# Feed-forward attention of a decoder layer: the masked keys written by ScalarE, the normalised rows by POOL, and their turn moved behind the transposed probabilities

## The chip, the cores and the metric

The kernel runs on one core of a Trainium2 chip. The metric is the device time of one execution in microseconds (us). The engines are PE (TensorE, matrix products), DVE (VectorE), ACT (ScalarE), POOL (GpSimd) and SP (SyncE, which issues the DMAs). PE alone writes to PSUM, which has eight banks; POOL cannot read it.

## What is computed

A decoder layer for 32 sequences of 56 tokens of width 128: an attention with a gated, triangular transformation of queries and keys; a cross attention to 1500 context rows for each sequence; and a feed-forward block that is itself a small transformer layer, with an attention of 16 heads of width 8 and eight experts of which each token takes two. Each of the three ends in a residual sum and a layer norm. The change is in the attention inside the feed-forward block:

```
h = _layernorm(x, ln1_g, ln1_b)
qkv = h @ w_qkv + b_qkv
q, k, v = jnp.split(qkv, 3, axis=-1)
...
scores = jnp.einsum('bqhd,bkhd->bhqk', q, k) / np.sqrt(DK)
attn = jax.nn.softmax(scores, axis=-1)
o = jnp.einsum('bhqk,bkhd->bqhd', attn, v).reshape(B, S, D)
x = x + o @ w_o + b_o
h = _layernorm(x, ln2_g, ln2_b).reshape(B * S, D)
logits = h @ gate_w + gate_b
```

## The kernel before

The program is written engine by engine. Each engine has its own list of instructions and works it off in order; semaphores (`wait_ge`, `then_inc`) tie the lists together. The tokens are cut into NT = 16 tiles of TP = 112 (two sequences). Four stages follow each other: the first attention, `body_a`; the cross attention, `body_b`; the feed-forward attention with the gate's logits, `body_c`; and the experts (`hidden`, `outputs`, `weigh`). Stages overlap at their seams: `body_b(NT)` and `body_b(NT + 1)` stand mixed with the first `body_c` on each engine.

`body_c(i, u)` is one step of a software pipeline. The order of the work is the order in which its lines are written. In step i an engine works on several tiles: i (projections and masks), i-1 (scores), i-2 (transposed probabilities), i-3 (sums over the keys), i-4 (output product, residual, statistics), i-5 (normalised rows and their turn) and i-6 (gate and the split of the rows into a high and a low part). `pipeline` writes steps 0 to 7 out, runs 8 to 15 in a hardware loop of four steps a round, and writes out the drain steps from 16 on.

What happens to a tile in `body_c`, with the lines of before:

- POOL copies the turned input rows to `hs` (L639). PE computes queries and keys with one product each (L1770, L1771) and the values of both sequences (L1773), all in PSUM bank 0.
- ACT adds the bias to the queries (L927, semaphore `c_q`). DVE waits for that and writes the keys (L1225): bias added, and four copies, each with the heads of the others set to zero by `quad_mask` (`km`, `c_km`). DVE then writes the masked values `vpf` (L1232, `c_vp`). As these three read the same bank, they are kept apart in time.
- PE computes the scores of one sequence and then of the other (L1747) to banks 1 to 4; between them it does the output product of tile i-4 (L1789).
- DVE takes the maxima (L1272) and subtracts them (L1277, `c_sub`); ACT takes the exponential (L949, `c_exp`).
- PE turns the probabilities by eight transposes (L1813, `c_ptr`), ACT copies them out (L944). PE sums over the keys (L1837 the probabilities, L1845 the values); DVE takes the reciprocal (L1288) and multiplies (L1290, `c_o`).
- PE does the output product (L1789); DVE adds the residual (L1245) and takes the statistics (L1247, L1250). POOL computes one over the standard deviation (`rstd`, L553 and L555, `c_rs`) and a sum for later (L647). DVE writes the normalised rows `h` (L1296, `c_h`).
- PE turns `h` (L1803, `c_ht`) into bank 0, which must have been read by all three readers of the projections. ACT applies scale and bias, which gives `h2s` (L937, `c_hte`); DVE, ACT and POOL split it (L1257, L953, L652), and PE computes the gate product (L1784, in the drain L1823).

In a step of PE the turn L1803 stands ahead of the transposes L1813, and both ahead of the sums. On ACT the order of a step is: queries of tile i, `h2s` of i-5, copy of i-2, exponential of i-1, high part of i-6. In the cross attention's last steps ACT applies the row scale (L863), copies the turned output (L870) and the turned probabilities (L853), and writes the turned normalised rows (L878); PE's product with the value weights is L1691. After the stage, `rstd_last` on POOL writes output rows with an instruction of the same form as L1296 (L632).

## Time and profile before

| what | us |
|---|---|
| median of 3 runs | 737.88 |
| lowest and highest | 727.25, 737.93 |
| the profiled execution | 738.37 |
| its span in the profile | 736.6 |
| busy: PE, DVE, ACT, POOL | 629.0, 450.0, 297.9, 179.9 |

The profile is one execution seen by the hardware profiler. An engine's share of the span is an average over four stages with different limits; the feed-forward attention takes some 110 us of the span. In a timeline row the number in front is the start in us from the span's start, the second is the duration, and a bracket gives the idle time of that engine before the instruction and what ended it. PEld is PE's weight load, which overlaps its products. The names are those of the tensors written and read; R is a large region shared by many tensors.

### The profile page before, as it was taken

Reading aid. Unit: us, or ns where it says so; the run is one execution under the profiler, and the core shown is the slowest. Engines: PE = TensorE matmul, PEld = TensorE weight load, DVE = VectorE, ACT = ScalarE, POOL = GpSimd, SP = SyncE. Lnnn points to the kernel's source line nnn. Section 1 sums busy time; section 2 is a strip of 40 time slices with the busy share of each in tenths; the row PEclk is TensorE's granted clock in tenths of the full one; section 3 lists DMA queues with packets and bytes.
Section 4 is the critical chain, followed back from the end, with each engine's and each line's share of the span. In section 5 each row is a group of like instructions: output and inputs, shape, how many; then the busy total and the mean of one; then the engine's idle time right before and its main releaser. Section 6 shows DMA issues by size and latency. Waiting matters only on the chain.

```text
span 736.6 us, 20820 instructions
## 1 busy us (share of the span) xinstructions
PE 629.0 (85%) x8906; PEld 430.3 (58%) x8906; DVE 450.0 (61%) x826; ACT 297.9 (40%) x596; POOL 179.9 (24%) x325
## 2 busy tenths in 40 slices
PE   5879679785876786999999987898779999999995
PEld 2444346554765663566666665666556667667663
DVE  4696976999256564677777638999732322222234
ACT  2641063223434351344444434454534444545431
POOL 8121312233133451022111142233320000000034
PEclk9889986987568696899999999999879999999998
DMA  4000000000003934498787200000003222112101
GB/s 92 0 1 0 1 1 4 4 1 2 4 5 93 219 89 121 101 199 198 196 199 190 72 1 2 3 4 0 2 1 105 89 80 79 26 53 78 65 12 38
DMA packets 27801, 44.82 MB, mean 61 GB/s; under 512 B 12491, under 2 KB 21373, under 8 KB 27715
## 3 DMA queue, kind: packets, MB, share of 16 engines
q1 hardware_dynamic: 27715, 43.56, 23.3%
q8 instruction: 68, 1.11, 0.7%
q14 instruction: 18, 0.15, 0.1%
HBM read 41.66 MB, written 1.89 MB: 59 GB/s over the span
## 4 chain that ended last, share of the span: by engine, by line
PE 54%; DVE 28%; issue 8%; ACT 6%; POOL 2%; SPq 1%; DMA 1%; DVEq 0%; ACTq 0%; POOLq 0%
PE ps L1731 13%; PE ps L1718 11%; PE ps L1632 8%; DVE small L1200 4%; PE ps L1527 4%; ACT R L888 3%; PE ps L1564 3%; PE ps L1477 2%; DVE R L1048 2%; PE ps L1592 2%; DVE R L1037 2%; DVE R L1277 2%; DVE R L1052 2%; DVE wb_rep L986 2%; DVE small L1272 1%
## 5 line engine op out<-in xcount | busy, mean ns | idle before, releaser
L913 ACT ACTIVATE hid<-ps,b1e 128x448 f32<-128x448 f32 x128 | 76.5, 635 | 93.9 <-PE ps L1718 93.9
L1731 PE MATMUL ps<-hid,w2r 128*128 128x448 f32 x256 | 103.5, 548 | 1.6 <-DVE qx L1373 0.9
L1364 DVE TENSOR_TENSOR R<-ps,R 128x448 f32<-128x448 f32 x32 | 20.0, 625 | 107.5 <-PE ps L1731 100.2
L1731 PEld LDWEIGHTS ps<-hid,w2r 128*128 128x128 f32 x256 | 48.7, 192 | 41.3 <-issue 39.8
L1632 PE MATMUL ps<-R,qtr 32*56 32x384 f32 x1024 | 61.2, 545 | 10.0 <-ACT R L888 5.0
L1718 PE MATMUL ps<-xh,w1h 128*128 128x448 f32 x128 | 57.4, 448 | 0.0
L1115 DVE STREAM_TRANSPOSE R<-R 128x1536 f32<-128x1536 f32 x32 | 55.0, 1753 | 0.1
L1477 PE MATMUL ps<-R,blockones 128*128 128x512 f32 (+9 forms) x108 | 42.0, 510 | 7.2 <-DVE R L1037 7.2
L1718 PE MATMUL ps<-xh,w1l 128*128 128x448 f32 x128 | 47.7, 373 | 0.0
L1718 PE MATMUL ps<-xl,w1h 128*128 128x448 f32 x128 | 47.3, 370 | 0.0
L1663 PE MATMUL ps<-R 125*56 125x128 f32 x768 | 46.0, 276 | 0.0
L524 POOL TENSOR_TENSOR early<-R 128x112 f32<-128x112 f32 (+7 forms) x16 | 25.2, 1577 | 84.2 <-DVE R L1052 61.2
L1663 PEld LDWEIGHTS ps<-R 125*56 125x56 f32 x768 | 42.0, 131 | 2.6 <-issue 2.3
L1200 DVE TENSOR_REDUCE small<-ps 120x1 f32<-120x1536 f32 x16 | 28.1, 1758 | 23.2 <-PE ps L1638 23.2
L621 POOL TENSOR_TENSOR w1l<-w1r,R 128x512 fp32r<-128x512 f32 x8 | 10.2, 1272 | 126.3 <-DVE R L1217 110.4
L853 ACT COPY R<-ps 125x480 f32<-125x480 f32 x48 | 25.4, 561 | 25.7 <-PE ps L1652 25.6
L1527 PE MATMUL ps<-R 32*32 32x8 f32 (+5 forms) x1536 | 24.0, 213 | 13.5 <-issue 10.0
L1477 PEld LDWEIGHTS ps<-R,blockones 128*128 128x128 f32 x108 | 20.4, 213 | 25.6 <-issue 13.5
L772 ACT COPY R<-ps 128x64 f32<-128x64 f32 (+5 forms) x44 | 14.6, 334 | 51.2 <-PE ps L1527 51.1
L888 ACT ACTIVATE R<-ps,small 120x1536 f32<-120x1536 f32 x16 | 24.7, 1542 | 22.6 <-DVE small L1206 22.6
L1527 PEld LDWEIGHTS ps<-R 32*32 32x32 f32 x1536 | 21.2, 134 | 19.5 <-issue 18.8
L1632 PEld LDWEIGHTS ps<-R,qtr 32*56 32x56 f32 x1024 | 16.8, 133 | 23.1 <-issue 14.4
(281 smaller groups left out, 1320.4 us busy)
## 6 DMA issues: line engine op xcount, KB each, us to landing
R<-in_ctx SPq DMA_DIRECT2D x16, 1344.0 KB
R<-ewk SPq DMA_DIRECT2D x8, 896.0 KB, 5.2
qtr<-qkeep SPq DMA_DIRECT2D x64, 56.0 KB, 3.0
R<-in_ctx SPq DMA_DIRECT2D x16, 156.0 KB
w1r<-in_L_ffn_W SPq DMA_DIRECT2D x8, 256.0 KB, 5.3
w2r<-in_L_ffn_W SPq DMA_DIRECT2D x8, 256.0 KB, 2.8
res<-in_x SPq DMA_DIRECT2D x1, 896.0 KB, 6.9
qkeep<-qx SPq DMA_DIRECT2D x8, 112.0 KB, 2.2
```

What stands on the lines that cost most here:

```text
L524: nc.gpsimd.tensor_tensor(o, groups(kT, half)[:, :, 0:t + 1], groups(qT, half)[:, :, t:t + 1].broadcast_to([128, HB * NK, t + 1]), ALU.mul ...
L853: nc.scalar.copy(pxT[0:CR, j % 2, r * 4 * QP:(r + 1) * 4 * QP], ps[0:CR, 4 + (3 * j + r) % 2, 0:4 * QP])\
L888: nc.scalar.activation(px[0:QP, i % 2].rearrange("p c (g n) -> p g c n", n=JL), ps[0:QP, 0:4, 0:SW].rearrange("p g (c n) -> p g c n", n=JL ...
L913: nc.scalar.activation(hid[:, n % 2, f, :], ps[:, 1 + f, 0:CW], ACT.Relu, bias=b1e[:, e % 2, f:f + 1]).then_inc(m_relu, 1)
L1115: dve.transpose(cT[:, i % 2, b].rearrange("p c k n -> p (c k n)"), ctxr[:, i % SLOTS, b, :]).then_inc(b_tr, 1)
L1200: dve.tensor_reduce(stat(i, MX, 1, QP), ps[0:QP, 0:4, 0:SW], AX.XY, ALU.max).then_inc(b_mx, 1)
L1477: mm = pe.matmul(ps[:, 2 * (n % 2) + lo // 512, 0:hi - lo], blockones[:, :], T_of[kind][:, lo:hi], start=True, stop=True)
L1527: mm = pe.matmul(ps[rs, bank, i * W:(i + 1) * W], x[rs, q * (HB // 2) + i, :], K[rs, b, 0:W], start=True, stop=True, tile_position=(32 * g ...
L1632: pe.matmul(ps[64 * b:64 * b + NS, g, 0:SW], qtr[rs, w, k, b * NS:(b + 1) * NS], cT[rs, w, b, :, k, :], start=(k == 0), stop=(k == 3 and g ...
L1663: mm = pe.matmul(ps[64 * b:64 * b + NS, 7, 0:D], pxT[0:CR, j % 2, c * QP + 64 * b:c * QP + 64 * b + NS], ctxr[0:CR, j % SLOTS, b, c * D:(c ...
L1718: mm = pe.matmul(ps[:, 1 + f, 0:CW], w[:, e % 2, f * 128:(f + 1) * 128], x[:, c * CW:(c + 1) * CW], start=(part == 0), stop=(part == 2))
L1731: mm = pe.matmul(ps[:, out_bank(n), 0:CW], w2r[:, e % 2, f, :], hid[:, n % 2, f, :], start=(f == 0), stop=(f == FC - 1))
```

## The change

1. ACT writes the masked keys. The DVE instruction L1225 goes; right behind the queries of the same tile ACT issues four activations, one for each masked copy, of 128x112 from PSUM, with a scale column (`quad_mask`) and a bias column (`key_bias`). DVE's masked values wait for the last of them. `key_bias`, the key bias times the mask, is a new small tensor that POOL computes once, before its part of the first attention.
2. POOL writes the normalised rows `h`, behind its `rstd` of the same tile and ahead of its sum L647; DVE's L1296 goes.
3. On PE the turn of `h` goes behind the transposes of the probabilities.
4. POOL's steps 8 to 15 of `body_c` are written out, in place of the loop.

```diff
+        key_bias = sb("key_bias", [128, 4])
...
+            pool.wait_ge(s_w2, NW2)
+            nc.gpsimd.tensor_tensor(key_bias[:, :], quad_mask[:, :], FK.broadcast_to([128, 4]), ALU.mult).then_inc(c_kb, 1)
             pool.memset(both_ones, 0.0).then_inc(c_ones, 1)
...
                     rstd(stat(u - 5, MV1 + 1), stat(u - 5, LN1), stat(u - 5, RS1), c_mv, c_ln, c_rs, j)
+                    if past(j, 4):
+                        pool.wait_ge(c_ht, j - 3)
+                    pool.wait_ge(c_rs, j + 1)
+                    pool.wait_ge(c_kb, 1)
+                    nc.gpsimd.tensor_scalar(stage[0:TP, (u - 5) % 4, 2, :], stage[0:TP, (u - 5) % 4, 0, :], stat(u - 5, MV1), stat(u - 5, RS1),
+                                            ALU.subtract, ALU.mult).then_inc(c_h, 1)
...
-            pipeline(pool, NT, 7, 8, 4, body_c, first=4)
+            for i in range(4, NT + 7):
+                body_c(i, i % 4)
...
                     nc.scalar.activation(qs[:, u % 2, :], ps[:, 0, 0:TP], ACT.Identity, bias=FQ).then_inc(c_q, 1)
+                    if at(i, 0):
+                        act.wait_ge(c_kb, 1)
+                    for f in range(4):
+                        last = nc.scalar.activation(km[:, u % 2, f, :], ps[:, 0, TP:2 * TP], ACT.Identity, bias=key_bias[:, f:f + 1],
+                                                    scale=quad_mask[:, f:f + 1])
+                    last.then_inc(c_km, 1)
...
-                    dve.wait_ge(c_q, i + 1)
-                    if past(i, 2):
-                        dve.wait_ge(c_sc, i - 1)
-                    dve.scalar_tensor_tensor(km[:, u % 2, :, :], ps[:, 0, TP:2 * TP].unsqueeze(1).broadcast_to([128, 4, TP]), FK,
-                                             quad_mask[:, :].unsqueeze(2).broadcast_to([128, 4, TP]), ALU.add, ALU.mult)\
-                        .then_inc(c_km, 1)
+                    dve.wait_ge(c_km, i + 1)
...
-                j = i - 4
-                if live(j, NT):
-                    dve.wait_ge(c_rs, j + 1)
-                    if past(j, 4):
-                        dve.wait_ge(c_ht, j - 3)
-                    dve.tensor_scalar(h, y, stat(u, MV1), stat(u, RS1), ALU.subtract, ALU.mult).then_inc(c_h, 1)
...
+                if at(i, 2):
+                    hidden_turn(NT - 1)
+                    pe.wait_ge(b_hte, NT)
+                j = i - 2
+                if live(j, NT):
+                    pe.wait_ge(c_exp, j + 1)
+                    if past(j, 1):
+                        pe.wait_ge(c_pte, j)
+                    for k in range(8):
+                        mm = pe.transpose(ps[0:TP, 5 + k // 4, (k % 4) * QP:(k % 4 + 1) * QP], pf[0:QP, v, k * TP:(k + 1) * TP],
+                                          ident[0:QP, 0:QP])
+                    mm.then_inc(c_ptr, 1)
                 j = i - 5
                 if live(j, NT):
                     pe.wait_ge(c_h, j + 1)
```

(The lines that PE's part adds in front of the turn are taken away behind it, unchanged.)

Where the instructions stand. The line numbers of the changed kernel are a few higher than those of the kernel before. Rows are in the engine's own order; x4 means four of the same kind.

ACT, one tile in the middle of the stage, before: queries, `h2s`, copy of the turned probabilities, exponential, high part.

```order
L927 ACTIVATE R<-ps,cols 128x112
L937 ACTIVATE R<-ps,cols 128x112
L944 COPY R<-ps 112x960
L949 ACTIVATE R<-R 120x896
L953 CAST xh<-R 128x112
```

The same tile on ACT in the changed kernel (L941 is the key write, L953 now `h2s`):

```order
L937 ACTIVATE R<-ps,cols 128x112
L941 ACTIVATE R<-ps,key_bias,quad_mask 128x112 x4
L953 ACTIVATE R<-ps,cols 128x112
L960 COPY R<-ps 112x960
L965 ACTIVATE R<-R 120x896
L969 CAST xh<-R 128x112
```

Four key writes came in between the queries and everything else of the step.

ACT where the cross attention ends and tiles 0 and 1 begin, before (L863, L870, L853 and L878 belong to the cross attention, L927 is the first and the second query write):

```order
L863 ACTIVATE onx<-ps,small 120x128
L927 ACTIVATE R<-ps,cols 128x112
L870 COPY oxT<-ps 128x112
L853 COPY R<-ps 125x480
L878 ACTIVATE xT<-ps,cols 128x112
L853 COPY R<-ps 125x480 x2
L927 ACTIVATE R<-ps,cols 128x112
L863 ACTIVATE onx<-ps,small 120x128
L870 COPY oxT<-ps 128x112
```

The same place in the changed kernel:

```order
L873 ACTIVATE onx<-ps,small 120x128
L937 ACTIVATE R<-ps,cols 128x112
L941 ACTIVATE R<-ps,key_bias,quad_mask 128x112 x4
L880 COPY oxT<-ps 128x112
L863 COPY R<-ps 125x480
L888 ACTIVATE xT<-ps,cols 128x112
L863 COPY R<-ps 125x480 x2
L937 ACTIVATE R<-ps,cols 128x112
L941 ACTIVATE R<-ps,key_bias,quad_mask 128x112 x4
L873 ACTIVATE onx<-ps,small 120x128
L880 COPY oxT<-ps 128x112
```

The key writes of tile 0 stand ahead of the copy of the turned output, and those of tile 1 ahead of the row scale.

PE, one full tile before, from the output product to the next projections (L1803 the turn, L1813 the transposes, L1837 and L1845 the sums):

```order
L1789 MATMUL ps<-w_o,R 112x128
L1747 MATMUL ps<-R 56x224 x4
L1803 MATMUL ps<-ident,stage 128x112
L1813 MATMUL ps<-ident,R 112x120 x8
L1837 MATMUL ps<-R,wb_rep 32x56 x16
L1845 MATMUL ps<-R 32x56 x16
L1770 MATMUL ps<-R,wqkv 128x112
```

and in the changed kernel:

```order
L1794 MATMUL ps<-w_o,R 112x128
L1752 MATMUL ps<-R 56x224 x4
L1807 MATMUL ps<-ident,R 112x120 x8
L1820 MATMUL ps<-ident,stage 128x112
L1842 MATMUL ps<-R,wb_rep 32x56 x16
L1850 MATMUL ps<-R 32x56 x16
L1775 MATMUL ps<-R,wqkv 128x112
```

The turn and the transposes changed places; all else of PE's order stayed.

## Rows read from the trace of the kernel before

**Rows 1.** One line, L1232: number, durations ns (min/median/max), first and last start.

```profile
L1232 DVE TENSOR_TENSOR R<-ps,half_mask x16: 410/415/416, 434.9 to 517.6; 112x256 f32<-112x256 f32 x16
```

**Rows 2.** Windows view of tiles 7 to 15: busy us by engine, granted clock.

```profile
core 0: us, PE busy (x) PEld busy (x) DVE busy (x) ACT busy (x) POOL busy (x), PEclk, DMA share, GB/s
472.69:517.63 44.94, 39.66 (x812) 29.01 (x808) 42.30 (x98) 22.27 (x40) 14.99 (x40) 1.00 0.01 2
```

**Rows 3.** Timeline, one tile, DVE and ACT: start, duration, engine, line.

```profile
489.56 0.41 DVE L1232 TENSOR_TENSOR R<-ps,half_mask 112x256 f32<-112x256 f32 x1
...
490.88 1.08 DVE L1272 TENSOR_REDUCE small<-ps 120x16 f32<-120x896 f32 x1
...
491.99 1.09 DVE L1277 TENSOR_TENSOR R<-ps,small 120x896 f32<-120x896 f32 x1
...
493.12 0.95 ACT L949 ACTIVATE R<-R 120x896 f32<-120x896 f32 x1 [0.91 <-DVE R L1277]
...
493.97 0.27 ACT L953 CAST xh<-R 128x112 f32 x1
...
494.15 0.35 ACT L927 ACTIVATE R<-ps,cols 128x112 f32<-128x112 f32 x1
...
494.53 0.68 DVE L1225 SCALAR_TENSOR_TENSOR R<-ps,cols,quad_mask 128x448 f32<-128x448 f32 x1
...
495.13 0.42 DVE L1232 TENSOR_TENSOR R<-ps,half_mask 112x256 f32<-112x256 f32 x1
```

**Rows 4.** ACT groups (number, busy us, mean ns), and a timeline row of four.

```profile
L937 ACT ACTIVATE R<-ps,cols 128x112 f32<-128x112 f32 x16 | 7.1, 445 | 22.7 <-PE ps L1803 22.7
...
L753 ACT ACTIVATE w1r<-R,quad_mask 128x128 f32<-128x128 f32 x12 | 3.8, 405 | 0.0
...
99.03 1.27 ACT L753 ACTIVATE w1r<-R,quad_mask 128x128 f32<-128x128 f32 x4
```

**Rows 5.** Timeline at the seam of cross and feed-forward attention, ACT and PE.

```profile
433.96 0.35 ACT L927 ACTIVATE R<-ps,cols 128x112 f32<-128x112 f32 x1 [3.34 <-PE ps L1773]
434.21 0.24 ACT L870 COPY oxT<-ps 128x112 f32<-128x112 f32 x1
...
434.50 0.35 PEld L1691 LDWEIGHTS ps<-xwvT,oxT 128*112 128x112 f32 x2 [0.30 <-ACT oxT L870]
...
441.38 0.35 ACT L927 ACTIVATE R<-ps,cols 128x112 f32<-128x112 f32 x1 [3.82 <-PE ps L1773]
441.63 0.36 ACT L863 ACTIVATE onx<-ps,small 120x128 f32<-120x128 f32 x1
```

**Rows 6.** POOL's group of the form of L1296.

```profile
L632 POOL TENSOR_SCALAR v_nat<-v_nat,gt,gs 112x128 f32<-112x128 f32 x12 | 9.7, 823 | 0.3
```

**Rows 7.** Timeline of the same tile, PE and POOL.

```profile
490.08 0.29 PE L1803 MATMUL ps<-ident,stage 112*128 112x112 f32 x1 [0.43 <-DVE R L1232]
...
491.14 0.43 POOL L652 TENSOR_TENSOR xl<-R 128x112 f32 x1 [3.62 <-DVE R L1257]
...
491.68 0.37 POOL L639 COPY R<-xT 128x224 f32 x1
...
492.63 0.60 PE L1773 MATMUL ps<-wqkv,R 128*112 128x128 f32 x4
```

**Rows 8.** Timeline of the drain, last normalised rows.

```profile
540.47 0.55 POOL L555 TENSOR_TENSOR small<-small,minus_half 112x1 f32<-112x1 f32 x1
...
541.06 0.47 DVE L1296 TENSOR_SCALAR stage<-stage,small 112x128 f32<-112x128 f32 x1 [1.07 <-POOL small L555]
```

**Rows 9.** Timeline of the drain, weight loads of two gate products.

```profile
529.20 0.28 PEld L1823 LDWEIGHTS ps<-gate_w,R 128*112 128x112 f32 x2
...
532.89 0.27 PEld L1823 LDWEIGHTS ps<-gate_w,R 128*112 128x112 f32 x2 [0.71 <-ACT R L937]
```

**Rows 10.** Eight transposes in a full tile and in the drain, and the drain's window (columns as rows 2).

```profile
490.20 1.00 PE L1813 MATMUL ps<-ident,R 120*112 120x120 f32 x8
...
523.36 1.77 PE L1813 MATMUL ps<-ident,R 120*112 120x120 f32 x8
...
522.00:527.00 5.00, 4.77 (x91) 3.51 (x83) 3.69 (x10) 2.58 (x6) 2.77 (x5) 0.66 0.01 3
```

More of the change, by code:

```diff
@@ L305, in build @@
         b_h = sem("b_h"); b_ht = sem("b_ht"); b_hte = sem("b_hte"); b_rb = sem("b_rb")
-        c_zero = sem("c_zero"); c_ones = sem("c_ones"); c_hs = sem("c_hs"); c_qkv = sem("c_qkv"); c_q = sem("c_q"); c_km = sem("c_km"); c_vp = sem("c_vp")
+        c_zero = sem("c_zero"); c_ones = sem("c_ones"); c_hs = sem("c_hs"); c_qkv = sem("c_qkv"); c_q = sem("c_q"); c_km = sem("c_km"); c_kb = sem("c_kb"); c_vp = sem("c_vp")
         c_sc = sem("c_sc"); c_mx = sem("c_mx"); c_sub = sem("c_sub"); c_exp = sem("c_exp"); c_ri = sem("c_ri")
@@ L1238, in body_c @@
                 j = i - 4
-                y, h = stage[0:TP, u % 4, 0, :], stage[0:TP, u % 4, 2, :]
+                y = stage[0:TP, u % 4, 0, :]
                 if live(j, NT):
@@ L1792, in body_c @@
                     scores_c(j, u - 1, 1)
-                j = i - 5
-                if live(j, NT):
-                    pe.wait_ge(c_h, j + 1)
-                    if live(i, NT):
-                        pe.wait_ge(c_vp, i + 1)
-                        pe.wait_ge(c_q, i + 1)
-                        pe.wait_ge(c_km, i + 1)
-                    elif past(j, 2):
-                        pe.wait_ge(c_lg, j - 1)
-                        pe.wait_ge(c_hte, j)
-                    pe.transpose(ps[:, 0, 0:TP], stage[0:TP, (u - 5) % 4, 2, :], ident[0:TP, 0:TP]).then_inc(c_ht, 1)
                 if at(i, 2):
@@ L1815, in body_c @@
                     mm.then_inc(c_ptr, 1)
+                j = i - 5
+                if live(j, NT):
+                    pe.wait_ge(c_h, j + 1)
+                    if live(i, NT):
+                        pe.wait_ge(c_vp, i + 1)
+                        pe.wait_ge(c_q, i + 1)
+                        pe.wait_ge(c_km, i + 1)
+                    elif past(j, 2):
+                        pe.wait_ge(c_lg, j - 1)
+                        pe.wait_ge(c_hte, j)
+                    pe.transpose(ps[:, 0, 0:TP], stage[0:TP, (u - 5) % 4, 2, :], ident[0:TP, 0:TP]).then_inc(c_ht, 1)
                 j = i - 6
```

## Prediction

> **What bounds the kernel now.** I first asked where the feed-forward attention runs: the 16 executions of the masked-value product, L1232, start between 434.9 and 517.6 us [rows 1], so the change can touch some 110 of the span's 736.6 us, and the expert stage behind it moves as a block. The windows view of 45 us of the stage [rows 2] is the tempting one: VectorE (DVE) is busy 42.30 of 44.94 us, ScalarE (ACT) 22.27, POOL 14.99, PE 39.66 at the full granted clock (2.4 GHz). That says "unload DVE onto ACT and POOL". But a busy share does not say what the next tile waits for, so I read the timeline of one tile [rows 3]. Call the start of L1232 V. V = 489.56 and then 495.13: a tile takes 5.57 us. The reader is to see a ring in which each step waits for the one before, by data or by its engine's order:
>
> - V to the maxima L1272: 1.32 us of short DVE work (490.88);
> - L1272 to the subtraction L1277: 1.11 (491.99), and to the exponential L949 on ACT: 1.13 (493.12), for which ACT had sat idle 0.91;
> - L949 to the cast L953 0.85, to the query write L927 0.18 (494.15);
> - L927 to the key write L1225 on DVE 0.38 (494.53), and to the next L1232 0.60 (495.13).
>
> Sum 1.32 + 1.11 + 1.13 + 0.85 + 0.18 + 0.98 = 5.57. The last 0.98, from the start of L927 to the next V, is what the change replaces. The maxima stand behind L1232 in DVE's order, and the query write behind the last tile's exponential in ACT's; both stay so, and the ring is closed in both kernels. The reciprocal, the product and L1296 fill DVE's gap inside the ring: they make it look saturated, but the ring does not go through them.
>
> **The change part by part.**
>
> *Key write on ACT.* One DVE instruction of 0.68 goes. Four ACT instructions with a scale and a bias pointer come, 128x112 from PSUM, all behind L927, and L1232 waits for the last (c_km in place of c_q). Behind the waiting L1232 stand all of DVE's next tile, the maxima with it, and for these wait ACT's exponential and PE's turn: the wait is in the ring. Price of one: the same form stands in L937, 445 ns [rows 4]. Its overlap with the next: L927, bias alone, takes 0.35 at 441.38 and is followed at 441.63, spacing 0.25 [rows 5]; four scaled copies take 1.27 us together at 0.405 each, spacing (1.27 - 0.405) / 3 = 0.29 [rows 4]. About 0.10 of each is hidden, with one pointer or on SBUF, so I take 0.345 for a key write. From L927 to V: 0.25 to the first, 3 x 0.345, 0.445 for the last, 0.035 until DVE starts = 1.76. Against 0.98: +0.78 a tile. Low side, the spacing of L927 for all: 0.25 + 0.75 + 0.445 + 0.035 = 1.48, +0.50. High side, no overlap at all: 0.35 + 4 x 0.445 + 0.035 = 2.16, +1.18. It cannot go below nothing on any row for ACT: four such writes would have to fit in 0.7 us.
>
> ScalarE: Activation LUTs in the Trainium skill, section "What ACT_TABLE_LOAD costs", says that each pointer operand adds some 93 ns, and that neighbours overlap by 93 ns. The trace agrees (0.35 with one pointer, 0.445 with two; overlap 0.10) [rows 4, 5]. By the page's own figures such a write takes 466 ns at a spacing of 373, and the total below would be an estimated 17 us.
>
> The 0.78 counts in the tiles whose V closes such a ring, 2 to 15: 14 x 0.78 = 10.9. Tiles 0 and 1 pay differently, since their key writes stand in ACT's order ahead of the cross attention's last steps. At tile 0 the copy L870 starts 0.25 behind L927 (433.96, 434.21), and PE starts L1691 right after it, at 434.50 [rows 5]; PE then works on to the projections of tile 1. At tile 1 L863 stands 0.25 behind L927 (441.38, 441.63) [rows 5], and the last residual, its statistics and the first maxima follow from it. Each is pushed by four spacings: 2 x 4 x 0.345 = 2.8 (2.0 and 3.6 by the bounds).
>
> *Normalised rows on POOL.* DVE loses L1296 (0.34), which lay in its gap: worth nothing. POOL does the same form in 823 ns (L632) [rows 6]. In the ring POOL copies hs at V + 2.12 (491.68), behind xl (491.14) [rows 7]; then 0.4 for it, 0.8 for the two small steps and 0.82: done at V + 4.1. The turn that wants it comes behind the next V, past V + 6: 2 us of cover. The end of the pipeline has none: POOL's power step starts at 540.47, DVE's L1296 at 541.06 for 0.47, and PE's last turn is next [rows 8]. With 0.82 for 0.47: +0.4 once (0 to 0.8).
>
> *The turn behind the transposed probabilities.* PE used to stand 0.43 for L1232 ahead of both (L1803 at 490.08) [rows 7]; now the eight transposes run meanwhile. But PE is not in the ring: the tile's projections, of which L1773 is the last, end at 493.23 [rows 7], and the query write comes at 494.15 [rows 3]: 0.9 unused. Nothing gained. In the new ring the turn follows V + 0.4, the sums take 1.0, hs is there at V + 2.5, the projections end at V + 3.7 and the query write comes at V + 4.6: still 0.9 over. In the drain it costs. There the gate product of the same step follows the turn: at 529.20 the transposes had covered ACT's h2s; one step on, with none, PE waited 0.71 for it (532.89) [rows 9]. In the new order the first waits like the second: +0.8 (0 to 1.0).
>
> *POOL written out* spares POOL the branch and register steps of two rounds: hs was late by them once, 0.1 at most. *key_bias* is one tiny POOL instruction far ahead, when POOL idles. SP's queue and the DMAs are not touched.
>
> Sum: 10.9 + 2.8 + 0.4 + 0.8 - 0.1 = 14.8. It is made against the profiled execution (738.37, span 736.6), 0.5 above the median of 737.88: 753.2 for one like it, 752.7 as a median. By the low bounds 7.0 + 2.0 = 9.0, so 746.9; by the high ones 16.5 + 3.6 + 0.8 + 1.0 = 21.9, so 759.8. The three times before spread from 727.25 to 737.93, so a median some us low is possible too; I carry the low end to 743.
>
> **The rivals.**
>
> *DVE was the bound, and its relief pays (faster).* DVE's tile falls by 0.60 and 0.34 to 4.6 us; PE then sets the pace at 5.57 less the 0.43 seen at L1803, 5.1. Over 11 full tiles that is -5: 733 us. For it: 42.30 busy of 44.94 [rows 2]. Against: L1232 now waits for the fourth key write. It decides once query and key writes together take under 0.98 up to V, a spacing under some 0.13, and no ACT row here is that short.
>
> The Trainium skill, Perfetto Trace Analysis, section "Optimizing Scalar/DVE Operations", argues this rival's way: where DVE is saturated, moving work to ScalarE or POOL may make sense. The trace here shows a full queue whose ring goes through ACT [rows 3].
>
> *Cheap key writes (within 2%).* Spacing 0.25 for all: 746.9. For it: the 0.25 behind L927. Against: the 0.10 more that L937 takes.
>
> *PE's clock falls (slower still).* At 6.35 us a tile PE works 5 and pauses 1.3. In this stage's drain, with pauses, eight transposes took 1.77 us in place of 1.00, in a stretch with a granted clock of 0.66, so for the most part at the low level of 1.2 GHz [rows 10]; PE's 5 us would be 8.5 at worst, 2.15 over the ring. In five tiles: +11, 764. Against: the steady stretch paused 0.43 a tile at full clock [rows 2, 7], and none of the new pauses is above 0.5.
>
> *POOL comes late.* POOL's round grows to 2.9 us. Were xl held back so that hs came 0.5 behind its need in 11 tiles: +5.5, 758. Against: 0.9 of slack, and xl waits for DVE work at V + 1.3, as before.
>
> **How the numbers follow.** Forecast (key writes near 0.345) 0.72, cheap key writes 0.12, relief 0.06, clock 0.06, POOL 0.04. The predicted time is the forecast's, 752.7. The range of 743 to 760 takes in the bounds of the key write; it leaves out the relief and most of the clock case. Two per cent, about what a measurement of this kernel can tell from no change, is 14.8 us: the forecast lies on that very line. Of its 0.72 I put 0.37 above, with 0.10 of clock and POOL and 0.02 for a low median before: slower 0.49. Faster by over 2% wants a time under 723, relief and a low run together: 0.03. Within: 0.48.
>
> **What would show it.** V to V near 6.35 in the full tiles; four key writes of 445 ns at a spacing of 0.345; DVE idle some 1.7 us in front of L1232 for ACT; L870 1.4 later behind tile 0's query write, and L863 behind tile 1's; POOL's rows at 0.82, waited for by PE only at the end; one more exposed gate product in the drain. It is wrong if V to V stays under 5.57, if DVE does not wait for ACT there, or if the low clock level shows up in the full tiles.

## The result and the profile after

The changed kernel takes 753.33 us (median of 4 runs, 744.66 to 756.65), the kernel before 735.85 in the runs beside it (727.25 to 737.93): ratio 1.0214, 95% interval 1.0151 to 1.0276. One of the four runs, 756.65, counts as slow, being over 1.5% above the fastest, and is left out of the ratio, which is therefore smaller than that of the two medians. By the ratio the change makes the kernel slower by some 16 us. The forecast was 752.7 us, with the chance split almost evenly over "within 2%" and "slower by over 2%"; the ratio lies close to that line and its interval reaches both sides of it.

The profiled execution took 751.53 us, with a span of 749.8. First the key writes: the source view of the two lines (number, durations ns min/median/max, first and last start).

```profile
L941 ACT ACTIVATE R<-ps,key_bias,quad_mask x64: 433/447/464, 430.9 to 528.7; 128x112 f32<-128x112 f32 x64
...
L1243 DVE TENSOR_TENSOR R<-ps,half_mask x16: 424/425/425, 432.4 to 529.1; 112x256 f32<-112x256 f32 x16
...
  ACT R L941: 35.8, 16
```

There are 64 writes of 447 ns (median), and under the masked values (L1232 before, [rows 1]) stands the line that matters: in all 16 tiles DVE stood idle for ACT's last key write, 35.8 us in sum. The windows view of tiles 7 to 15 answers to [rows 2]:

```profile
478.00:529.15 51.15, 41.65 (x811) 29.40 (x809) 35.63 (x81) 32.13 (x72) 21.46 (x48) 1.00 0.01 2
```

DVE's busy time fell from 42.30 to 35.63 us, as the change intends, and the stretch grew from 44.94 to 51.15 us at the same granted clock of 1.00: 0.78 more for each of its eight periods. The timeline of one tile shows where, as [rows 3] did:

```profile
490.82 0.42 DVE L1243 TENSOR_TENSOR R<-ps,half_mask 112x256 f32<-112x256 f32 x1 [1.72 <-ACT R L941]
...
492.14 1.08 DVE L1283 TENSOR_REDUCE small<-ps 120x16 f32<-120x896 f32 x1
...
493.35 1.09 DVE L1288 TENSOR_TENSOR R<-ps,small 120x896 f32<-120x896 f32 x1
...
494.47 0.95 ACT L965 ACTIVATE R<-R 120x896 f32<-120x896 f32 x1 [1.37 <-DVE R L1288]
...
495.33 0.27 ACT L969 CAST xh<-R 128x112 f32 x1
...
495.50 0.35 ACT L937 ACTIVATE R<-ps,cols 128x112 f32<-128x112 f32 x1
...
495.75 1.44 ACT L941 ACTIVATE R<-ps,key_bias,quad_mask 128x112 f32<-128x112 f32 x4
...
497.23 0.42 DVE L1243 TENSOR_TENSOR R<-ps,half_mask 112x256 f32<-112x256 f32 x1 [1.72 <-ACT R L941]
```

Read it in the same order: 1.32 to the maxima, 1.21 to the subtraction, 1.12 to the exponential, 0.86 to the cast, 0.17 to the query write, all as before to 0.01 but for 0.10 on DVE. Then 1.73 from the query write (495.50) to the next masked values (497.23), where 0.98 stood. The four writes take 1.44 together, a spacing of (1.44 - 0.447) / 3 = 0.33. This tile takes 6.41 us and the next 6.31; such small differences between tiles stood in the kernel before too.

To compare kernels I cut the profiled execution of each at five marks: the first query write, the second, the first maxima, the last masked values V15, and the experts' first product. The stages ahead of the first mark hold the same instructions in all kernels, but for the small `key_bias`, and still end anywhere from 425.6 to 436.4 us, so a span alone says little; the lengths behind the mark say more. The clock is the mean granted one between V15 and the experts. Each row is one execution.

| kernel | q0 to q1 | to maxima | to V15 | to experts | clock there | to the end | sum |
|---|---|---|---|---|---|---|---|
| before | 7.42 | 2.60 | 73.65 | 16.86 | 0.87 | 202.1 | 302.6 |
| after | 9.65 | 3.93 | 84.89 | 18.48 | 0.80 | 202.2 | 319.1 |
| e9 (after again) | 9.51 | 3.93 | 84.92 | 17.19 | 0.90 | 200.3 | 315.9 |
| e1 | 7.30 | 2.60 | 73.64 | 19.51 | 0.73 | 202.4 | 305.4 |
| e8 | 7.10 | 2.60 | 73.64 | 17.24 | 0.85 | 201.1 | 301.6 |
| e2 | 9.63 | 3.93 | 86.35 | 17.80 | 0.87 | 200.8 | 318.5 |
| e4 | 9.34 | 3.57 | 79.74 | 19.53 | 0.75 | 203.0 | 315.1 |
| e3 | 9.49 | 3.94 | 85.36 | 20.72 | 0.67 | 202.5 | 322.0 |
| e10 (e3 again) | 9.82 | 3.93 | 85.31 | 21.78 | 0.59 | 201.3 | 322.1 |
| e12 | 9.74 | 3.94 | 85.37 | 20.42 | 0.68 | 203.0 | 322.5 |
| e11 | 9.46 | 3.94 | 84.90 | 20.92 | 0.60 | 202.7 | 322.0 |
| e5 | 7.12 | 2.59 | 71.44 | 17.59 | 0.81 | 202.4 | 301.1 |
| e6 | 7.22 | 2.59 | 68.81 | 16.95 | 0.90 | 202.6 | 298.2 |
| e7 | 9.77 | 3.93 | 80.80 | 18.32 | 0.82 | 202.9 | 315.7 |

Each ratio below is measured against the kernel before, timed on the same chip as the run. Before against after: seam (the first two columns) +3.6, ring (the third) +11.2, drain (the fourth) +1.6, experts +0.1: +16.5. The span grew by only 13.2, as the stages ahead ended 3.3 earlier in that execution.

### The profile page after: what moved, and what is told of

It is laid out like the page before. It is cut to its first block and busy times, and to the rows that moved or that the text cites. A ratio compares the mean times of both kernels' runs of the same rounds, so it can differ in the third digit from the quotient of the medians.

```text
span 749.8 us, 20831 instructions
## 1 busy us (share of the span) xinstructions
PE 630.0 (84%) x8906; PEld 430.2 (57%) x8906; DVE 437.0 (58%) x794; ACT 317.5 (42%) x660; POOL 195.2 (26%) x342
## 5 line engine op out<-in xcount | busy, mean ns | idle before, releaser
L1736 PE MATMUL ps<-hid,w2r 128*128 128x448 f32 x256 | 101.9, 540 | 1.7 <-DVE qx L1378 0.9
L1668 PE MATMUL ps<-R 125*56 125x128 f32 x768 | 46.7, 279 | 0.0
L1668 PEld LDWEIGHTS ps<-R 125*56 125x56 f32 x768 | 42.8, 133 | 2.6 <-issue 2.3
L863 ACT COPY R<-ps 125x480 f32<-125x480 f32 x48 | 25.4, 562 | 25.4 <-PE ps L1657 25.4
L1482 PEld LDWEIGHTS ps<-R,blockones 128*128 128x128 f32 x108 | 20.1, 210 | 26.5 <-DVE R L1053 13.2
L1532 PEld LDWEIGHTS ps<-R 32*32 32x32 f32 x1536 | 20.4, 130 | 18.9 <-issue 18.2
```

Of the source, the lines that this page charges most:

```text
L863: nc.scalar.copy(pxT[0:CR, j % 2, r * 4 * QP:(r + 1) * 4 * QP], ps[0:CR, 4 + (3 * j + r) % 2, 0:4 * QP])\
L1482: mm = pe.matmul(ps[:, 2 * (n % 2) + lo // 512, 0:hi - lo], blockones[:, :], T_of[kind][:, lo:hi], start=True, stop=True)
L1532: mm = pe.matmul(ps[rs, bank, i * W:(i + 1) * W], x[rs, q * (HB // 2) + i, :], K[rs, b, 0:W], start=True, stop=True, tile_position=(32 * g ...
L1668: mm = pe.matmul(ps[64 * b:64 * b + NS, 7, 0:D], pxT[0:CR, j % 2, c * QP + 64 * b:c * QP + 64 * b + NS], ctxr[0:CR, j % SLOTS, b, c * D:(c ...
L1736: mm = pe.matmul(ps[:, out_bank(n), 0:CW], w2r[:, e % 2, f, :], hid[:, n % 2, f, :], start=(f == 0), stop=(f == FC - 1))
```

## The experiments

### e1 and e8: the keys back on DVE

e1 is the changed kernel with DVE writing the keys again; the other three parts of the change stay.

```diff
-                    for f in range(4):
-                        last = nc.scalar.activation(km[:, u % 2, f, :], ...)
-                    last.then_inc(c_km, 1)
...
-                    dve.wait_ge(c_km, i + 1)
+                    dve.wait_ge(c_q, i + 1)
+                    if past(i, 2):
+                        dve.wait_ge(c_sc, i - 1)
+                    dve.scalar_tensor_tensor(km[:, u % 2, :, :], ...).then_inc(c_km, 1)
```

> The changed kernel with the key write back on DVE; the normalised rows on POOL, the turn behind the transposes and POOL's written-out steps stay. Ring theory: the masked values follow each other at 5.5 to 5.6 us in the full tiles again, as before, since DVE's freed 0.34 us lies in its gap; only the drain's 0.8 + 0.4 us remain, so 735 to 741 us and a ratio of 1.00 to 1.005. Rival, DVE was the bound: relieved of the normalised rows it would fall to 5.2 us a tile, a ratio of 0.99. Rival, POOL's rows or the moved turn cost the time: 5.8 us or more a tile and a ratio of 1.01 or more.

Measured: 739.6 us, ratio 1.0031 (0.9996 to 1.0065). The ring and the seam are back to those of before to some 0.1 us (73.64 and 2.60 in the table). So ACT's key writes carry the whole slowdown that a measurement can tell.

e8 is e1 with the turn ahead of the transposes again on PE: of the change only POOL's rows, the written-out steps and the unused `key_bias` are left.

```diff
+                j = i - 5
+                if live(j, NT):
+                    pe.wait_ge(c_h, j + 1)
...
+                    pe.transpose(ps[:, 0, 0:TP], stage[0:TP, (u - 5) % 4, 2, :], ...).then_inc(c_ht, 1)
                 j = i - 2
...
-                j = i - 5
```

> The kernel before with the normalised rows on POOL and POOL's steps written out; key write on DVE and PE's order as before. Theory: 5.56 us a full tile; in the drain the gate product of step 17 is covered again, so from the last masked values to the experts' first product 17 us as before, against 19.5 with the turn moved; the last turn waits 2.3 us in place of 1.8. Ratio 1.000 to 1.002. Rival, POOL's rows make the drain longer and not PE's order: 19 us or more there.

Measured: 734.08 us, ratio 1.0001 (0.9965 to 1.0038). The windows of the drain of e8 and of e1, from V15 to the experts (columns as in [rows 2]):

```profile
513.41:530.65 17.24, 12.48 (x317) 10.09 (x313) 11.75 (x32) 7.89 (x15) 9.64 (x18) 0.85 0.01 2
```
```profile
515.21:534.72 19.51, 14.14 (x316) 11.51 (x313) 11.95 (x32) 7.56 (x15) 9.92 (x18) 0.73 0.01 2
```

From these two I first read that the moved turn costs 2 to 3 us in the drain, not the 0.8 forecast. The clocks differ as well (0.85 and 0.73), so the pair can't say that; e9 and e11 below were made for it.

### e2: the key writes alone

The kernel before with `key_bias` and ACT's key writes, and nothing else of the change.

```diff
+                    for f in range(4):
+                        last = nc.scalar.activation(km[:, u % 2, f, :], ps[:, 0, TP:2 * TP], ACT.Identity, bias=key_bias[:, f:f + 1],
+                                                    scale=quad_mask[:, f:f + 1])
+                    last.then_inc(c_km, 1)
...
-                    dve.scalar_tensor_tensor(km[:, u % 2, :, :], ...).then_inc(c_km, 1)
+                    dve.wait_ge(c_km, i + 1)
```

> The kernel before with the key write alone moved to ACT (and key_bias on POOL). Ring theory: 6.3 to 6.4 us from masked values to masked values, four key writes 0.33 to 0.35 apart, DVE idle some 1.3 us for ACT (the normalised rows still fill part of its gap); 11 us in tiles 2 to 15 and 3 at the seam, so 749 to 754 us, ratio 1.017 to 1.024. Rival, the other parts cause half of the loss: ratio of 1.01 or less.

Measured: 752.17 us, ratio 1.0203 (1.0165 to 1.0241). One edit gives what the whole change gives. Timeline of its ring:

```profile
484.75 0.35 ACT L930 ACTIVATE R<-ps,cols 128x112 f32<-128x112 f32 x1
...
485.00 1.44 ACT L934 ACTIVATE R<-ps,key_bias,quad_mask 128x112 f32<-128x112 f32 x4
...
486.47 0.42 DVE L1236 TENSOR_TENSOR R<-ps,half_mask 112x256 f32<-112x256 f32 x1 [1.45 <-ACT R L934]
...
487.00 0.29 PE L1807 MATMUL ps<-ident,stage 112*128 112x112 f32 x1 [1.18 <-DVE R L1236]
```

From the query write to the masked values 486.47 - 484.75 = 1.72. DVE's idle time is 0.27 shorter than in the changed kernel, since the normalised rows are still its own, and that makes no difference to the ring. In this order of PE the turn L1807 waits 1.18 for DVE. In nearly all tiles that too lies off the ring, but two of them took 7.12 and 7.03 us instead of 6.3 to 6.5. This is the first of the two:

```profile
472.88:480.00 7.12, 6.23 (x101) 4.90 (x101) 4.71 (x11) 4.22 (x9) 1.87 (x5) 0.76 0.01 2
```

Its mean granted clock was 0.76 (so was the second's), and right behind the wait of 1.18 the eight transposes took 1.69 us in place of 1.0. With the key writes on ACT and PE's order as before, a low clock does therefore show up in full tiles. In the changed kernel, where the transposes run ahead of the turn, it does not, and its ring is 1.4 us shorter (84.9 against 86.35). The changed kernel also has the rows on POOL, and no run separates that part from PE's order here.

### e4: one pointer less

The bias pointer is left out of the key writes; the keys then lack their bias.

```diff
-                        last = nc.scalar.activation(km[:, u % 2, f, :], ps[:, 0, TP:2 * TP], ACT.Identity, bias=key_bias[:, f:f + 1],
-                                                    scale=quad_mask[:, f:f + 1])
+                        last = nc.scalar.activation(km[:, u % 2, f, :], ps[:, 0, TP:2 * TP], ACT.Identity,
+                                                    scale=quad_mask[:, f:f + 1])
```

> The changed kernel with the key bias left out of the key writes, so that each has one pointer operand (the scale) in place of two; the sums differ by that bias. Theory that the tile is as long as query and key writes in a row: each write 345 ns at a spacing of 0.24, 0.40 us less a tile (6.0 us), 5.6 us in tiles 2 to 15 and 0.8 at the seam, 744 to 747 us, ratio 1.010 to 1.015. Rival, the tile is set by something else that the change brought (the wait itself, POOL): 6.4 us and ratio 1.02 as in the changed kernel.

Measured: 747.44 us, ratio 1.0132 (1.0079 to 1.0185). Its timeline and source view:

```profile
487.35 0.34 ACT L937 ACTIVATE R<-ps,cols 128x112 f32<-128x112 f32 x1
...
487.60 1.07 ACT L941 ACTIVATE R<-ps,quad_mask 128x112 f32<-128x112 f32 x4
...
488.70 0.42 DVE L1243 TENSOR_TENSOR R<-ps,half_mask 112x256 f32<-112x256 f32 x1 [1.35 <-ACT R L941]
```
```profile
L941 ACT ACTIVATE R<-ps,quad_mask x64: 342/360/377, 432.4 to 524.4; 128x112 f32<-128x112 f32 x64
```

Four writes take 1.07 instead of 1.44, the spacing is (1.07 - 0.36) / 3 = 0.24, and a tile is 0.37 shorter: all of it arrives in the ring (84.89 against 79.74 in the table, 14 x 0.37 = 5.2). So the ring follows the length of the key writes at a second point: 0.09 us of ACT per write, times four, moves the tile one for one.

### e3, e10 and e12: more work for DVE

e3 puts one more DVE instruction (0.67 us, into a buffer free at that time) into DVE's gap of each tile. If DVE were a bound, it would cost some 0.6 us a tile.

```diff
                     dve.tensor_tensor(ofT[:, w, :], ps[:, 7, 0:TP], ri[:, w, :], ALU.mult).then_inc(c_o, 1)
+                    dve.scalar_tensor_tensor(accT[:, 0:4 * TP]..., ident[:, 0:TP]..., FK, quad_mask[:, :]..., ALU.add, ALU.mult)
```

> The changed kernel with one more DVE instruction a tile, of the form of the removed key write but from SBUF and into space that nothing reads then, put behind the normalised output (L1301). It takes some 0.5 to 0.7 us. Ring theory: DVE's idle time ahead of the masked values shrinks by that much, from 1.72 to about 1.1 us, and the tile stays at 6.4 us and the time at that of the changed kernel, ratio 1.02. Rival, DVE's work is the bound: +0.6 us a tile, 7 to 8 us in all, ratio 1.03.

Measured: 757.46 us, ratio 1.0279 (1.0236 to 1.0322), against 1.0214 for the changed kernel. The ring grew by 0.5 us in sum, not by 8; but the time did rise. To see if that is real both ran again on one chip, as e9 (the changed kernel, no edit) and e10 (the kernel of e3).

> The changed kernel as it is, once more, timed beside e10 and e11 on one chip. My theory (the ring through ACT: 0.8 a tile, 11 of the some 15 us): ratio to the kernel before 1.021 as the first time, full tile 6.3 to 6.5 us. If the first measurement was a lucky or unlucky set: outside 1.015 to 1.028.

> The kernel of e3 again (the changed kernel with one more VectorE instruction of some 0.6 us a tile in VectorE's gap). Ring theory: full tile 6.3 to 6.5 us, and the same ratio as e9 within 0.003; the 1.028 of e3 was then the spread between sets of runs, or work in the drain. VectorE-bound theory: at 0.6 x 14 = 8 us more, ratio 0.011 above e9. In between, some 0.007 above e9 again as in e3, with a full tile unchanged: the dose costs in the drain, where a tile's VectorE work is waited for; the time from the last masked values to the experts' first product would then be 2 to 3 us above e9's.

Measured: e9 752.89 us, 1.0210 (1.0164 to 1.0256); e10 758.67 us, 1.0289 (1.0246 to 1.0331). So the rise is real: the dose costs 0.8%, 5.8 us between the two medians. In the table most of it is in the drain: 21.78 us against 17.19. So the doses in the drain alone were the suspect, and e12 leaves them out.

```diff
                     dve.tensor_tensor(ofT[:, w, :], ps[:, 7, 0:TP], ri[:, w, :], ALU.mult).then_inc(c_o, 1)
+                    if live(i, NT):
+                        dve.scalar_tensor_tensor(accT[:, 0:4 * TP]..., ident[:, 0:TP]..., FK, quad_mask[:, :]..., ALU.add, ALU.mult)
```

> The dose of e10 in steps 3 to 15 alone (13 of the 16 doses); none in the drain. In the traces of e10 and e3 the full tiles took 6.3 to 6.5 us as without the dose, and the drain 3 to 4 us more, at a mean granted clock of 0.59 and 0.67 against 0.80 and 0.90. If the ring goes past VectorE's gap and the dose costs in the drain (my theory): from the first query write to the last masked values 98.4 to 99.1 us, ratio 1.021 to 1.024, the time from the last masked values to the experts' first product 17 to 19 us. If VectorE's extra work costs in the full tiles after all: ratio 1.027 to 1.029. If the dose in the full tiles already lowers the clock of the drain: full tiles unchanged, that time 20 to 22 us, ratio 1.027 to 1.029.

Measured: 757.42 us, ratio 1.0289 (1.0252 to 1.0325). My theory of this run fell: with no dose in the drain the ratio is that of e10, and the third case held. A full tile of e12 on DVE, the dose being L1303:

```profile
490.36 0.67 DVE L1303 SCALAR_TENSOR_TENSOR R<-ident,cols,quad_mask 128x448 f32<-128x448 f32 x1
...
492.15 0.42 DVE L1243 TENSOR_TENSOR R<-ps,half_mask 112x256 f32<-112x256 f32 x1 [1.12 <-ACT R L941]
```

The dose eats idle time, 1.72 becomes 1.12, and the period of most tiles does not see it. The 0.45 by which the ring grew (85.37 for 84.92) lies in two tiles, which took 6.76 and 6.54 us in place of 6.40 and 6.41. The first of them, e12:

```profile
493.56 0.18 DVE L1261 BATCH_NORM_AGGREGATE small<-small 112x2 f32<-112x6 f32 x1 [0.46 <-DVE small L1258]
...
494.77 0.47 PE L1778 MATMUL ps<-R,wqkv 128*128 128x112 f32 x2 [0.86 <-POOL R L642]
```
```profile
492.15:498.91 6.76, 5.21 (x98) 3.24 (x95) 5.06 (x12) 4.02 (x9) 2.68 (x6) 0.88 0.02 4
```

DVE stood 0.46 us between two instructions of its statistics, and 0.23 in the same place four tiles on. e3 and e10 show both gaps in the same tiles, e9 has neither. In the first of these tiles PE then waited 0.86 for POOL's copy instead of 0.52, and the granted clock fell to a mean of 0.88, where the same tile of e9 has 1.00. So the extra instruction has a side effect within the full tiles that no theory of mine had; what caused the gaps the profile does not show.

The larger part is the granted clock after the last full tile. Windows of e9 and of e12, eight us from V15 + 4 on and the whole way from V15 to the experts:

```profile
535.41:543.41 8.00, 6.47 (x104) 4.36 (x103) 5.70 (x15) 3.82 (x9) 3.69 (x7) 0.79 0.01 2
531.41:548.60 17.19, 11.30 (x308) 8.27 (x306) 11.88 (x31) 7.56 (x15) 8.92 (x18) 0.90 0.01 2
```
```profile
534.96:542.96 8.00, 6.71 (x95) 4.61 (x95) 5.35 (x12) 3.61 (x8) 3.67 (x7) 0.58 0.01 2
530.96:551.38 20.42, 14.55 (x307) 11.02 (x305) 12.55 (x32) 7.55 (x15) 9.91 (x18) 0.68 0.01 2
```

The drain has the same PE instructions in both. In e9 they run at a mean clock of 0.90, in e12 at 0.68, and PE's sum over the keys shows what that means: L1842 of the first drain step takes 0.60 in e9 and 0.98 in e12 (L1845 there). PE enters the drain in the same way in both: the first drain step starts 3.78 us behind V15, after a wait of 2.02. Why the dose comes with a lower clock there, the runs do not say.

### e11: the turn ahead in the drain only

The changed kernel; from step 16 on the turn stands ahead of the transposes.

```diff
+                if not live(i, NT):
+                    turn_rows()
                 if at(i, 2):
                     hidden_turn(NT - 1)
...
+                if live(i, NT):
+                    turn_rows()
```

> The changed kernel, but in the drain steps (from step 16) the turn of the normalised rows stands ahead of the transposed probabilities again; in the full steps it stays behind them. If the moved turn costs in the drain what I forecast (0.8): the time from the last masked values to the experts' first product falls by 0.8 to 1 us against e9, ratio 0.001 below it. If it is the 2 to 3 us that the traces of e1 and e8 differed by (19.51 and 17.24): falls by 2 to 3 us, ratio 0.003 to 0.004 below e9. If that difference was a matter of the granted clock alone: no change, and the new first wait of PE is for POOL's rows, 1.8 to 2.3 us.

Measured: 753.72 us, ratio 1.0237 (1.0179 to 1.0294), not to be told from e9. The profiled drain took 20.92 us at a clock of 0.60, so a drain without the moved turn can be longer than one with it. The price at full clock is read from e9. PE, the second drain step, e9:

```profile
541.78 0.47 PE L1794 MATMUL ps<-w_o,R 128*112 128x128 f32 x2 [1.29 <-DVE R L1301]
...
542.91 0.26 PE L1820 MATMUL ps<-ident,stage 112*128 112x112 f32 x1
543.71 0.36 PE L1828 MATMUL ps<-gate_w,R 128*112 128x8 f32 x2 [0.54 <-ACT R L953]
544.00 0.60 PE L1842 MATMUL ps<-R,wb_rep 112*32 112x56 f32 x32
```

and the same step of before:

```profile
528.07 0.47 PE L1789 MATMUL ps<-w_o,R 128*112 128x128 f32 x2 [1.29 <-DVE R L1290]
528.38 0.26 PE L1803 MATMUL ps<-ident,stage 112*128 112x112 f32 x1
...
529.30 0.27 PE L1823 MATMUL ps<-gate_w,R 128*112 128x8 f32 x2
529.50 0.60 PE L1837 MATMUL ps<-R,wb_rep 112*32 112x56 f32 x32
```

From the output product to the sums it takes 2.22 us against 1.43: +0.79, since the gate product now waits 0.54 with nothing beside it. That is the 0.8 of the forecast, and the first reading of e1 and e8, a price of 2 to 3 us, does not hold.

### e5, e6 and e7: cutting the ring

If the ring is what costs, a shorter ring should pay. In all three ACT writes the queries (and in e7 the keys) ahead of the last tile's exponential, not behind it. e5 is the kernel before with this edit; e7 the changed kernel with it; e6 is e1 with it, the turn behind the transposes only in the full steps.

```diff
-                j = i - 1
-                if live(j, NT):
-                    act.wait_ge(c_sub, j + 1)
-                    p = pf[0:QP, (u - 1) % 2, :]
-                    nc.scalar.activation(p, p, ACT.Exp, scale=SCALE_HD).then_inc(c_exp, 1)
...
                     nc.scalar.activation(qs[:, u % 2, :], ps[:, 0, 0:TP], ACT.Identity, bias=FQ).then_inc(c_q, 1)
...
+                j = i - 2
+                if live(j, NT):
+                    act.wait_ge(c_sub, j + 1)
+                    p = pf[0:QP, (u - 2) % 2, :]
+                    nc.scalar.activation(p, p, ACT.Exp, scale=SCALE_HD).then_inc(c_exp, 1)
```

> The kernel before, with ACT writing a tile's queries ahead of the last tile's exponential instead of behind it; DVE keeps the key write and the normalised rows. Ring theory: the ring through the exponential is cut, and DVE's own list is next: 5.4 to 5.5 us a full tile in place of 5.57, a little more saved in tiles 2 to 6, 2 to 3 us in all, ratio 0.996. Rival, the ring was never what mattered: 5.57 us and ratio 1.00; or the exponential now comes late for its transposes: above 5.6.

> The same with the normalised rows on POOL and POOL's steps written out, and the turn behind the transposes only where a projection follows (in the drain it stays ahead); the key write stays on DVE. Ring theory: with the ring cut, DVE's relief pays after all: 5.1 to 5.2 us a full tile, set by DVE and PE alike, 5 to 7 us less in tiles 2 to 15 and 0.5 more at the end, 732 us, ratio 0.992. Rival, POOL's late rows or PE's queue hold it at 5.4 or more: ratio 0.997 or more.

> The changed kernel with only ACT's order changed: queries and key writes ahead of the last tile's exponential. The ring through DVE's maxima is cut; what is left waits for the exponential, which now stands behind four key writes and is needed by the transposes: 5.7 to 5.9 us a full tile in place of 6.4, 6 to 8 us less, ratio 1.010 to 1.013. Rival, ACT's added work itself is the bound and the order does not matter: 6.4 us, ratio 1.02.

Measured: e5 730.9 us, ratio 0.9995 (0.9961 to 1.0028); e6 730.32 us, 0.9961 (0.9928 to 0.9993); e7 748.01 us, 1.0204 (1.0149 to 1.0259). (The kernel before had a median of 733.71 there; for e5 the two medians alone would give 0.996, at the lower end of its interval.) Most full tiles came out as expected (5.34 to 5.51 us in e5, 5.09 to 5.26 in e6, 5.72 to 5.75 in e7; one tile each of e5 and e6 took 5.62 and 5.52, two of e7 6.13 and 6.50). The ratios of all three are above what was expected. A tile of e6:

```profile
477.90 0.35 ACT L937 ACTIVATE R<-ps,cols 128x112 f32<-128x112 f32 x1 [0.38 <-PE ps L1777]
478.15 0.94 ACT L942 ACTIVATE R<-R 120x896 f32<-120x896 f32 x1
...
478.77 0.68 DVE L1235 SCALAR_TENSOR_TENSOR R<-ps,cols,quad_mask 128x448 f32<-128x448 f32 x1
479.36 0.41 DVE L1242 TENSOR_TENSOR R<-ps,half_mask 112x256 f32<-112x256 f32 x1
```

The query write now waits for PE's projections, so the ring has passed to PE. e6 is the fastest version measured here; its gain of 0.4% is small, and its interval just excludes none. In e7 the table shows 4.1 us gained up to V15 where 13 tiles of 0.6 would give 8. It had gained 1.0 from the second to the fourth masked values (11.6 us for 12.7), lost 2.0 in the next tile (7.18 for 5.15), and gained 5.1 behind it. The tile that lost, e7:

```profile
454.41:461.59 7.18, 6.02 (x98) 4.55 (x98) 3.64 (x5) 3.49 (x8) 0.00 (x0) 0.76 0.01 2
```
```profile
455.27 1.43 PE L1807 MATMUL ps<-ident,R 120*112 120x120 f32 x8 [2.07 <-ACT R L948]
```

PE waited 2.07 us in front of the transposes for the exponential, which this order puts behind the key writes; in the changed kernel it did not wait for it in this tile. The mean granted clock was 0.76, for 0.98 there. And e7's sum in the table equals that of e9 (315.7, 315.9), as its ratio equals that of e9: what the ring gave, the early tiles, the drain (+1.1) and the experts (+2.6) took back in that execution. How much of the last two belongs to the edit is open; the same kernel differed by 1.3 and 1.9 there (after, e9). So the length of the tiles follows the ring in all three kernels, but only in e6 can the kernel's time be told to be shorter for it.

## Why the prediction was right, and where it was off

**The total.** Forecast +14.8 us. Measured +16.5 behind the first mark in the profiled executions, and some +16 by the ratio. That the median, 753.33, came within 0.6 us of the forecast is in part luck: the sum was 1.7 us too small, and its base, 737.88, lay 2.0 above the 735.85 of the kernel before in the runs beside the change.

**The ring.** Right, and nearly right in size. Forecast: +0.78 a tile and 10.9 us in tiles 2 to 15; measured +0.78 in the full tiles and 11.2 up to V15. The excess lies in one early tile, from the third to the fourth masked values, which grew by 1.28 (4.40 to 5.68). PE was busy for 5.32 of these 5.68 us, at a granted clock of 0.50 for 0.61 before: it seems that PE at its low clock, and not the ring alone, set the pace there; no run tests it, and no term of the sum held it. Key write spacing 0.345 forecast, 0.33 measured; 1.76 from query write to V forecast, 1.73 measured. Part of the agreement is luck: ACT's part came out 0.03 shorter, and in the tile shown DVE's 0.10 longer. The choice between the bounds fell on the nearest row, and the 0.25 of the low side belongs to writes with fewer pointers (0.24 in e4). By the figures of the Trainium skill (ScalarE: Activation LUTs, "What ACT_TABLE_LOAD costs") the spacing would be an estimated 0.373, which is 0.04 too long. That each pointer operand adds some 93 ns, as that page says, agrees with the runs: 447 - 360 = 87 ns from e4 to the changed kernel.

**The seam.** The place was right, the term mis-sized: 2.8 forecast, 3.6 measured, which is the upper bound that the prediction gave it, and for another reason. ACT, the changed kernel:

```profile
430.68 0.35 ACT L937 ACTIVATE R<-ps,cols 128x112 f32<-128x112 f32 x1 [3.34 <-PE ps L1778]
430.93 1.45 ACT L941 ACTIVATE R<-ps,key_bias,quad_mask 128x112 f32<-128x112 f32 x4
432.25 0.27 ACT L880 COPY oxT<-ps 128x112 f32<-128x112 f32 x1
```

And PE behind it:

```profile
432.57 0.77 PE L1696 MATMUL ps<-xwvT,oxT 128*112 128x128 f32 x2 [1.39 <-ACT oxT L880]
...
435.06 4.17 PE L1668 MATMUL ps<-R 125*56 125x128 f32 x48
```

L880 starts 1.57 behind the query write where 0.25 stood [rows 5], so the push is the 1.3 to 1.4 forecast, and from the second query write to the first maxima it is 1.33. But between the two query writes it is 2.2: PE, which had waited 1.39 for that copy, then ran its 48 products L1668 in 4.17 us, where L1663 had taken 3.38. The windows between the two query writes, changed kernel and kernel before:

```profile
430.68:440.33 9.65, 8.26 (x80) 7.40 (x86) 1.79 (x6) 3.86 (x11) 1.81 (x5) 0.65 0.00 0
```
```profile
433.96:441.38 7.42, 7.35 (x80) 6.51 (x86) 2.29 (x7) 2.62 (x6) 1.81 (x5) 0.77 0.00 0
```

The mean granted clock was 0.65 for 0.77. The forecast counted the wait and not what the clock does behind it. That the wait brought the lower clock is read from their order in the trace; no run varies the wait alone at this place.

**POOL's rows.** Right. They take 801 ns each, 823 forecast, and the ring does not see them (e8: ratio 1.0001). The end of the pipeline does: the changed kernel's last turn waits 2.27 us for POOL, where PE waited 1.79 for DVE, +0.48 for the +0.4 of the sum.

```profile
554.47 0.80 POOL L652 TENSOR_SCALAR stage<-stage,small 112x128 f32<-112x128 f32 x1 [0.17 <-issue]
```
```profile
555.33 0.45 PE L1820 MATMUL ps<-ident,stage 112*128 112x112 f32 x1 [2.27 <-POOL stage L652]
```

**The moved turn.** Right in the drain: +0.79 at full clock for a forecast of 0.8. In the full tiles the forecast was that nothing is gained. With the keys on DVE that holds (e1 and e8: 73.64 us of ring in both). With the keys on ACT it is doubtful: e2, with the turn ahead, has a ring 1.4 us longer and a low clock in two tiles.

**The drain as a whole.** Here the working was incomplete. It treated the drain's length as fixed but for its two terms of 0.8 and 0.4. With the same instructions it takes 17.19 or 18.48 us in two executions of the changed kernel, and 16.9 to 21.8 over all kernels, nearly in the order of the granted clock (table). No term of the sum covers that, but the range was wide enough to hold it.

**The rivals.** The relief of DVE did not pay: DVE's busy share fell from 94% to 70% of the full tiles, and the tiles got longer. e8 shows it most plainly: it takes only the normalised rows, 0.34 us a tile, off DVE, and the ring stays at 73.64 us for 73.65. The Trainium skill's advice (Perfetto Trace Analysis, "Optimizing Scalar/DVE Operations") speaks of a saturated engine; this case shows that DVE's 42.30 busy of 44.94 us did not make it the bound. The cheap key write (spacing 0.25) needed one pointer less: e4 measured 0.24 and a ratio of 1.0132, about the 746.9 us of that rival. POOL did not come late: PE waits 0.51 us for POOL's `hs` ahead of the projections, off the ring, since their end (494.23) is still 1.27 ahead of the query write (495.50).

```profile
493.10 0.47 PE L1775 MATMUL ps<-R,wqkv 128*128 128x112 f32 x2 [0.51 <-POOL R L642]
...
493.63 0.60 PE L1778 MATMUL ps<-wqkv,R 128*112 128x128 f32 x4
```

PE's clock did not fall in the full tiles of the changed kernel (1.00), where the rival put it. But it did fall in two full tiles of e2, and in the changed kernel it was low at the seam, in the early tiles and in the drain. Its mechanism is at work in this kernel; its place and its price were not as put.

## What to carry to other kernels

Before work is moved off a busy engine, follow what one tile waits for, once around: a queue that is 94% busy was not the bound, and every 0.1 us put on the idle engine inside the ring came back in the length of the tile. Price the new instruction in its exact form (operands, pointers) and by its spacing, not by its duration alone. And where a kernel's stages contain pauses, compare executions section by section with the granted clock beside each, and repeat before reading 2 us as the effect of an edit.

## What the runs showed of the hardware that was not expected

- The drain's time follows the granted clock: 17.2 us at 0.90, 18.5 at 0.80, 20.4 at 0.68, 20.9 at 0.60, 21.8 at 0.59 (e9, after, e12, e11, e10). In e9, e11 and e12 the low clock begins in the same place, behind a pause: PE had waited 2.02 us for the last subtraction (1.20 in the kernel before, where the products right behind it still took 0.60), and the products right behind it took 1.01 in place of 0.60. The three differ in how long it then stays low.
- One DVE instruction of 0.67 us a tile, in a gap where nobody waited for it, cost 0.7 to 0.8% of the kernel's time three times (1.0279, 1.0289, 1.0289 against 1.0214, 1.0210). In the profiled executions 0.5 us of that is in the ring, in two tiles with a gap on DVE, and 2 to 4.6 us in the drain at its lower clock. Each interval alone touches that of the kernel without the dose; the three agree. The link is not explained.
- A second pointer operand of an ACT instruction (128x112 from PSUM) costs 87 ns, and stays visible when four follow each other: spacing 0.33 with two, 0.24 with one.
